# Graph attention layer: denominator matmuls of two tile pairs issued together, ring of masks with four slots

### Which function is being tuned?

```python
h = _layernorm(x, ln1_g, ln1_b)
Wh = h @ W
f_src = Wh @ a[:F_OUT, 0]
f_dst = Wh @ a[F_OUT:, 0]
e = f_src[:, None] + f_dst[None, :]
e = jnp.where(e >= 0, e, ALPHA * e)
att = jax.nn.softmax(jnp.where(adj > 0, e, MASK_VAL), axis=1)
h_prime = att @ Wh
x = x + h_prime @ fc_w.T + fc_b
h2 = _layernorm(x, ln2_g, ln2_b)
m = jax.nn.gelu(h2 @ fc1_w.T + fc1_b, approximate=False)
return x + m @ fc2_w.T + fc2_b
```

### What does the change do?

`DEN_EVERY` = 2: the narrow matmuls of steps q - 1 and q are issued behind the wide ones of step q, for odd q; each step's last narrow matmul still adds one to the semaphore that releases the slots. The mask ring `RM` goes from two slots to four (16 KB more of each partition's SBUF); the ring of signs stays at two under a name of its own, `RS`. The size of the scratch for dynamic DMA is set to 512. All matmuls stay, and each accumulates in the same order.

```diff
@@ -30,7 +30,9 @@
 PAIR = 2
 NQ = NT // PAIR
 RA = 4
-RM = 2
+RM = 4
+RS = 2
+DEN_EVERY = 2
 RX = 4
 SUB = 256
 NS = BLK // SUB
@@ -147,7 +149,7 @@
         sact = part(24, 2)[0:NT, 0:3 * P].rearrange("p (c n) -> p c n", c=3)
 
         adj_ring = part(0, 16).bitcast(I32).rearrange("p (r n) -> p r n", r=RA)
-        sign_ring = part(16, 4).bitcast(BF16).rearrange("p (r n) -> p r n", r=RM)
+        sign_ring = part(16, 4).bitcast(BF16).rearrange("p (r n) -> p r n", r=RS)
         s_bc = part(20, 4).rearrange("p (r n) -> p r n", r=2)
         a_bc = part(24, 2)
         c_bc = part(26, 2)
@@ -452,7 +454,7 @@
         @block.scalar
         def _(act):
 
-            act.sem_inc(masks, 2 * RM)
+            act.sem_inc(masks, 2 * RS)
             act.sem_inc(wh_sb, 4)
             act.sem_inc(gelu_made, 2)
             act.wait_ge(consts_in, 16 * CONSTS)
@@ -518,7 +520,7 @@
                     if attn:
                         act.wait_ge(signed, ib * NQ + (q + (RA + 1)))
                         act.wait_ge(masks_free, ib * NQ + (q + 1))
-                        src = sign_ring[:, q % RM, :]
+                        src = sign_ring[:, q % RS, :]
                         act.activation(mpos[:, q % RM, :], src, ACT.Relu, scale=2.0).then_inc(masks, 1)
                         act.activation(mneg[:, q % RM, :], src, ACT.Relu, scale=-2.0).then_inc(masks, 1)
                     for h in range(HT):
@@ -699,7 +701,7 @@
                 dve.wait_ge(masks, ib * (2 * NQ) + (2 * q + 2))
                 for u in range(PAIR):
                     j = PAIR * q + u
-                    ins = dve.tensor_scalar(sign_ring[:, q % RM, u * BLK:(u + 1) * BLK], s_bc[:, par, :],
+                    ins = dve.tensor_scalar(sign_ring[:, q % RS, u * BLK:(u + 1) * BLK], s_bc[:, par, :],
                                             negd[:, j:j + 1], 0.5, ALU.is_ge, ALU.subtract)
                 ins.then_inc(sign_made, 1)
                 if q == NQ - 1:
@@ -711,8 +713,8 @@
                 k = ib * NQ + q
                 dve.wait_ge(sign_made, k + 1)
                 dve.wait_ge(adj_in[q % RA], ib * (16 * NQ // RA) + 16 * (q // RA + 1))
-                dve.scalar_tensor_tensor(out=sign_ring[:, q % RM, :], in0=adj_ring[:, q % RA, :], scalar=0.0,
-                                         in1=sign_ring[:, q % RM, :], op0=ALU.is_gt, op1=ALU.mult
+                dve.scalar_tensor_tensor(out=sign_ring[:, q % RS, :], in0=adj_ring[:, q % RA, :], scalar=0.0,
+                                         in1=sign_ring[:, q % RS, :], op0=ALU.is_gt, op1=ALU.mult
                                          ).then_inc(signed, 1)
 
             def epilogue(ib, q):
@@ -895,14 +897,16 @@
                     pe.matmul(ps_pos[:, :], wpos[:, j, :], mpos[:, r, cut], start=(j == 0), stop=(j == NT - 1))
                     pe.matmul(ps_neg[:, :], wneg[:, j, :], mneg[:, r, cut], start=(j == 0), stop=(j == NT - 1))
 
-                for c, (m, dw) in enumerate(((mpos, den_pos), (mneg, den_neg))):
-                    for u in range(PAIR):
-                        j = PAIR * q + u
-                        o = 32 * (2 * c + u)
-                        half = m[:, r, u * BLK:(u + 1) * BLK].bitcast(BF16)[:, 1::2]
-                        ins = pe.matmul(ps_den[o:o + 3, :], dw[:, j, :], half, start=(q == 0), stop=(q == NQ - 1),
-                                        tile_position=(0, o))
-                ins.then_inc(masks_free, 1)
+                if q % DEN_EVERY == DEN_EVERY - 1:
+                    for dq in range(q - DEN_EVERY + 1, q + 1):
+                        for c, (m, dw) in enumerate(((mpos, den_pos), (mneg, den_neg))):
+                            for u in range(PAIR):
+                                j = PAIR * dq + u
+                                o = 32 * (2 * c + u)
+                                half = m[:, dq % RM, u * BLK:(u + 1) * BLK].bitcast(BF16)[:, 1::2]
+                                ins = pe.matmul(ps_den[o:o + 3, :], dw[:, j, :], half, start=(dq == 0),
+                                                stop=(dq == NQ - 1), tile_position=(0, o))
+                        ins.then_inc(masks_free, 1)
                 if q == NQ - 1:
                     pe.wait_ge(masks_free, ib * NQ + (NQ + RM))
                     pe.sem_inc(attn_ps, 1)
@@ -1004,7 +1008,7 @@
     import concourse.bacc as bacc
     from concourse.bass_utils import run_bass_kernel_spmd
 
-    nc = bacc.Bacc("TRN2", target_bir_lowering=False, num_devices=1)
+    nc = bacc.Bacc("TRN2", target_bir_lowering=False, num_devices=1, dynamic_dma_scratch_size=512)
     g = {k.replace("L0_gnn_", ""): np.asarray(v) for k, v in inputs.items()}
 
     adj = g["adj"].reshape(NB, BLK, NQ, PAIR, P).transpose(0, 2, 4, 3, 1).reshape(NB, NQ, P, PAIR * BLK)
```

### What did one profiled run look like?

One profiled execution on the slowest core, in us unless ns is written; L12 is line 12 of the kernel. 1 busy time (PEld: TensorE's weight loads), 2 busy tenths in 40 slices (PEclk: granted clock), 3 DMA queues, 4 the chain that ended last, 5 costly groups with the idle time before them and its releaser, 6 DMA issues.

```text
span 1900.1 us, 32717 instructions
## 1 busy us (share of the span) xinstructions
PE 1770.1 (93%) x10286; PEld 1253.2 (66%) x10286; DVE 1608.9 (85%) x2404; ACT 1305.2 (69%) x1733; POOL 460.2 (24%) x414
## 2 busy tenths in 40 slices
PE   6978779999989998999999998999989998999998
PEld 6865336666666666766666666666666666666677
DVE  7869898989888998889888998889888988889831
ACT  4546567777767777777767776777767776777732
POOL 1120112222212222222222222222212122222222
PEclk9976689999999999999999999999999999999999
DMA  5515656565655555565556555565646555465510
GB/s 210 201 36 205 216 192 200 184 206 178 206 173 188 181 192 185 172 204 188 206 171 206 173 185 176 181 206 178 210 163 216 174 194 170 169 205 186 185 46 22
DMA packets 96151, 339.02 MB, mean 178 GB/s; under 512 B 11747, under 2 KB 12067, under 8 KB 93926
## 3 DMA queue, kind: packets, MB, share of 16 engines
q1 hardware_dynamic: 95974, 336.82, 52.8%
HBM read 319.90 MB, written 16.88 MB: 177 GB/s over the span
## 4 chain that ended last, share of the span: by engine, by line
issue 62%; POOL 15%; PE 14%; DVE 5%; ACT 2%; DMA 1%; POOLq 0%; SPq 0%; ACTq 0%; DVEq 0%; PEldq 0%
POOL m_lo L445 9%; POOL arena L435 5%; PE bank L848 3%; PE bank L949 3%; PE bank L965 3%; DVE arena L714 1%; PE bank L895 1%; DVE arena L702 1%; PE bank L834 1%; PE bank L896 1%; PE bank L903 1%; DMA arena<-in_adj_tiles 1%; DMA arena<-in_fc_wt 1%; ACT mneg L523 0%; ACT mpos L522 0%
## 5 line engine op out<-in xcount | busy, mean ns | idle before, releaser
L522 ACT ACTIVATE mpos<-arena 128x1024 fp32r<-128x1024 bf16 x512 | 542.3, 1059 | 297.1 <-PE bank L903 152.9
L714 DVE SCALAR_TENSOR_TENSOR arena<-arena 128x1024 bf16<-128x1024 int32 x512 | 674.1, 1317 | 29.6 <-DVE arena L750 4.5
L702 DVE TENSOR_SCALAR arena<-arena,negd 128x512 bf16<-128x512 f32 x1024 | 532.5, 562 | 105.5 <-ACT mneg L523 90.8
L523 ACT ACTIVATE mneg<-arena 128x1024 fp32r<-128x1024 bf16 x512 | 535.6, 1046 | 0.0
L895 PE MATMUL bank<-mpos,wpos 128*128 128x512 f32 x1024 | 458.6, 448 | 53.4 <-ACT mneg L523 28.7
L445 POOL TENSOR_TENSOR m_lo<-arena,m_hi 128x256 fp32r<-128x256 f32 x256 | 215.0, 844 | 927.0 <-ACT m_hi L532 927.0
L896 PE MATMUL bank<-mneg,wneg 128*128 128x512 f32 x1024 | 415.4, 406 | 0.0
L895 PEld LDWEIGHTS bank<-mpos,wpos 128*128 128x128 f32 x1024 | 199.5, 195 | 144.1 <-ACT mneg L523 39.9
L530 ACT ACTIVATE arena<-bank,fc_bias 128x256 f32<-128x256 f32 x256 | 118.7, 464 | 189.1 <-PE bank L949 165.2
L965 PE MATMUL bank<-fc_hi,m_hi 128*128 128x512 f32 x512 | 229.2, 448 | 11.6 <-POOL m_lo L445 10.1
L896 PEld LDWEIGHTS bank<-mneg,wneg 128*128 128x128 f32 x1024 | 200.7, 196 | 43.7 <-issue 14.4
(11 more groups left out here) (112 smaller groups left out, 1854.9 us busy)
## 6 DMA issues: line engine op xcount, KB each, us to landing
arena<-in_adj_tiles SPq DMA_DIRECT2D x512, 512.0 KB, 3.4
xin<-in_x SPq DMA_DIRECT2D x16, 1024.0 KB, 4.9
arena<-in_x SPq DMA_DIRECT2D x32, 512.0 KB, 4.5
out<-arena SPq DMA_DIRECT2D x32, 512.0 KB, 4.9
arena<-sac_dram SPq DMA_DIRECT2D x49, 256.0 KB, 6.9
arena<-in_fc_wt SPq DMA_DIRECT2D x2, 2048.0 KB, 9.8
fcw<-in_fc_wt SPq DMA_DIRECT2D x2, 128.0 KB, 2.8
arena<-in_fc_b SPq DMA_DIRECT2D x1, 256.0 KB, 4.4
```

Source lines behind the costliest of these rows:

```text
L522: act.activation(mpos[:, q % RM, :], src, ACT.Relu, scale=2.0).then_inc(masks, 1)
L523: act.activation(mneg[:, q % RM, :], src, ACT.Relu, scale=-2.0).then_inc(masks, 1)
L702: ins = dve.tensor_scalar(sign_ring[:, q % RM, u * BLK:(u + 1) * BLK], s_bc[:, par, :], negd[:, j:j + 1], 0.5, ALU.is_ge, ALU.subtract)
L714: dve.scalar_tensor_tensor(out=sign_ring[:, q % RM, :], in0=adj_ring[:, q % RA, :], scalar=0.0, in1=sign_ring[:, q % RM, :], op0=ALU.is_gt ...
```

### How long did it take before?

| what | us |
|---|---|
| median of 3 runs | 1906.74 (1904.76 to 1908.91) |
| span of the profiled execution | 1900.1 |
| TensorE matmul busy | 1770.1 (93%) |
| TensorE weight loads busy | 1253.2 (66%) |
| VectorE busy | 1608.9 (85%) |
| ScalarE busy | 1305.2 (69%) |
| GpSimd busy | 460.2 (24%) |

### Faster or slower?

Change in run time: -2.4%.

The changed kernel takes 1863.63 us (median of four, 1854.13 to 1868.52) against 1905.75 us for the kernel before (median of four). The ratio is 0.9759, 95% interval 0.9724 to 0.9794: it is faster by 2.4%, some 42 to 46 us. The profiled execution is the longest of the four (span 1866.7 us).

A forecast was written before the change was run, and what follows sets the result against it. TensorE was taken to bound the kernel; some 55 us saved by double groups, less a few microseconds given back through the MLP chains, left 51 us net and 1856 us, 8 times in 10 between 1834 and 1884.

The forecast's parts named there:

- The bound: Where the change acts, in steady state: TensorE sets the pace, busy 97.8 us of every 100, VectorE 90.5, rising to some 94%.
- The gross saving: TensorE's narrow matmuls, 256 double groups out of 512: 0.275 us saved each (70 us) or about 0.18 (46); some 55 taken.
- What the MLP chains would give back: Chains through the MLP: they return a few microseconds of the saving, leaving a likely net of 51 us.
- The four slots: Mask ring: four slots cost no waits, and part of TensorE's 35 us of waits for the masks may go too.
- The slower side: Double groups: halves don't overlap, late release holds ScalarE back, doubling TensorE's 35 us of waits; about 1940 us; slower 0.05.

The follow-up runs named there:

- the fastest kernel: The changed kernel with GpSimd's subtraction for the sixth hidden tile moved from behind the reciprocal root of step 11 to step 10, ahead of it: 1828.54 us.

### Why was the prediction right, and which of its terms were off?

**Main cause.** The kernel got faster because TensorE, which sets the pace, goes over to narrow tiles and back 256 times instead of 512, at about 0.275 us each time. The proof was made in the changed kernel with one wait taken out of its way (the subtraction told of below): with nothing more changed than two wide matmuls put between the two groups of four, it went from 1828.5 back to 1893.0 us. The Trainium skill says in TensorEngine Tiling (Array Packing), Key Properties, that changing the tiling mode, not just the tile, drains TensorE; the traces agree: 0.33 us from a wide to a narrow matmul instead of 0.235, and 0.23 from narrow group to narrow group.

**The bound** was said to be TensorE, busy 97.8 us in 100. That held. It is still the pace after the change. VectorE, foretold at some 94 (90.5 times 1907 over 1856 is 93), came to 91.8, and to 92.9 in the fastest kernel of these runs.

**The gross saving** of the double groups (the narrow matmuls of two steps, issued together) was put at some 55 us, between 46 and 70, by whether the second group of four follows after 0.235 or 0.33 us. It follows after 0.23, so the upper value was right: 70 us. With the disturbing wait taken out of the kernel before and out of the changed one, they took 1895.6 and 1828.5 us, 67 apart. This term was too small by 15.

**What the MLP chains would give back** was put at a few microseconds, the step from 55 to 51. It was some 25 us, and 23 of them are in one pair of steps. This is the term that was mis-sized: one wait of TensorE, in step 11 of the 32 steps of each block, for a subtraction of GpSimd's that feeds the MLP. GpSimd's program has a reciprocal root before that subtraction, which waits for VectorE, while the subtraction's own input has long been there. Before, TensorE stood there 0.64 us; without the narrow matmuls of step 10 it comes earlier and stands 1.00 us in most even blocks and 1.91 us in odd ones, and in five of the loop's 14 blocks a stretch at the 1.2 GHz level follows, which costs another 1.5 us. With the subtraction one place earlier in GpSimd's order the changed kernel took 1828.5 us, 35 less; the same move in the kernel before was worth 11.

**The two errors partly cancel**, 55 less 4 against 70 less 25, so that the 51 us foretold and the 42 to 46 measured are closer than the terms are. That much of the hit is luck. The predicted 1856 us was 8 us low; the range of 1834 to 1884 held the time.

**The four slots** were said to cost no waits and perhaps take some of TensorE's 35 us of waits for the masks away. They cost none: ScalarE's wait for the narrow matmuls, 135 us, vanished. But the 35 us stayed. The ring by itself, with the narrow matmuls ungrouped, is worth 11 us (1896.1). The grouping with two slots took 2148 us.

**The slower side** was to be a double group whose halves don't overlap and a late release that holds ScalarE back. The first didn't occur. The second is real, but only with two slots, and then far dearer than the 35 us reckoned for it.

TensorE's busy share misleads here. Between 1000 and 1100 us it fell from 97.8 to 96.3 us in 100 while the work done in them rose from 565 to 582 matmuls. The Trainium skill, in Trainium Kernel Development and Optimization, Performance Expectations, advises against judging how close a kernel is to its limit by matmul busy time, because matmuls are pipelined, and names the busy share of weight loads as a good measure; the traces agree: that share went from 67.5 to 69.1, and to 70.1 in the fastest kernel.

**Open:** VectorE's statistics come about 0.9 us later against TensorE's stream in odd blocks (and the first even one) than in the other even ones, which makes the stall 1.91 instead of 1.00 us; why they do is not shown. Nor is it shown how the 11 us that the deeper ring alone gave divide between it and the size of the scratch for dynamic DMA, which was set in the same run.

### What carries over to other kernels?

Count how often TensorE changes between full and column-tiled matmuls, read the distance of the starts around one change, and put the narrow work of several steps side by side, if there are enough buffers to keep what it reads; here the deeper ring alone gave 11 us, and the grouping alone lost 241. Then look at the places in the program where the engine that sets the pace waits for another one's program order: whatever is taken off its stream just before such a place is lost there, and moving one instruction in the order of an engine that is three quarters idle was worth 35 us, against the 42 of the change itself.

### What was not expected of the hardware?

- A stall of TensorE of 1.91 us was followed by a stretch at the lower clock in five of eight such stalls (in the one shown, a granted clock of 0.57 over the next 4 us), and none of the six stalls of 1.00 to 1.10 us was. A wait can thus cost nearly twice its length.
- The four narrow matmuls of a group start within 0.01 us of each other at four column positions, and so do those of the next group 0.23 us later; the next wide one starts 0.32 us behind them. Eight matmuls of 512 columns thus start within 0.23 us, where two wide ones do.
- The first stage differs between executions though all kernels have it alike: attention begins between 134.6 and 144.4 us in the profiled ones. In the two profiles of before and after, the stretch from 20 to 30 us is

```profile
20.00:30.00 10.00, 9.11 (x83) 8.69 (x82) 9.93 (x28) 5.79 (x10) 2.02 (x2) 1.00 0.54 193
```

before and

```profile
20.00:30.00 10.00, 9.49 (x47) 9.38 (x47) 9.93 (x29) 2.41 (x4) 2.02 (x2) 1.00 0.29 106
```

after. Little more than half as many matmuls, 47 against 83, fill the same time, spaced 0.213 instead of 0.112 us, though both rows print a clock of 1.00. In the profile of after this lasts until about 40 us, before only until 21; it accounts for the 8.4 us by which attention begins later there. It belongs to the execution and not to the change: with the deeper ring alone and in the fastest kernel attention begins at 134.7 us, as before, and in the kernel before with the subtraction moved at 138.1.
